# Cross attention on plain float32 keys and queries of a head pair, scores in two row halves

### Which function is being tuned?

```python
heads, dim_head = (16, 64)
x = layer_norm(x, ln_m_g, ln_m_b)          # context, (4, 512, 128)
lat = layer_norm(latents, ln_l_g, ln_l_b)  # (4, 256, 128)
q = lat @ Wq
kv_input = jnp.concatenate([x, lat], axis=1)
k, v = jnp.split(kv_input @ Wkv, 2, axis=-1)
q, k, v = (split_heads(q), split_heads(k), split_heads(v))
dots = jnp.einsum('bhid,bhjd->bhij', q, k) * dim_head ** (-0.5)
attn = jax.nn.softmax(dots, axis=-1)
out = jnp.einsum('bhij,bhjd->bhid', attn, v)
return out.transpose(0, 2, 1, 3).reshape(b, m, 1024) @ Wout
```

### Which lines change?

Keys and queries of a pair of heads are now computed plainly (two matmul groups for each batch) and stored in float32 with the two heads in the two halves of the rows (`xkq`); products of weights, splits and the high and low parts go. A unit is now one query tile of one batch, for both heads: its score matmuls are float32 on 64 rows, alternating between the two halves, into four banks. The maxima of both heads follow, then both exponentials. VectorE copies out two of three groups of transposes and ScalarE one; the weighted sum of a batch is done in two parts in two units.

```diff
-    "q": [("wqT", XP * D), ("wkT", XP * D)],
+    "q": [("wkq", (XP + 1) * 2 * P)],
...
-        kv_high = sb("kv_high", [P, B, KEYS], f32r)
-        kv_low = sb("kv_low", [P, B, KEYS], f32r)
+        sb("over_moments", [P, 2 * B * KEYS])
...
+        xkq = sb("xkq", [P, 2, KEYS + T])
...
-        xq_high = sb("xq_high", [P, 2, T], f32r)
-        xq_low = sb("xq_low", [P, 2, T], f32r)
...
             def cross_operands():
-                pe.wait_ge(loaded["q"], 16)
-                for h in range(XH):
-                    r = slice(XD * (h % 2), XD * (h % 2) + XD)
-                    c = slice((h // 2) * D, (h // 2 + 1) * D)
-                    bk, s = 2 + 2 * (h % 2) + h // 8, (h // 2) % 4
-                    last = mm(bank[bk][:, s * P:(s + 1) * P], col("q", "wqT")[r, c], col("q", "wkT")[r, c],
-                              start=True, stop=True)
-                    if s == 3:
-                        last.then_inc(prep_psum, 1)
...
-                def queries(it, u):
-                    pe.wait_ge(sx["acur_ready"], it * 2 + u % 2 + 1)
-                    mm(bank[6][:, T:2 * T], acur[:, u % 2, :], kvT[:, u // 2, S2:KEYS], start=True, stop=True)\
-                        .then_inc(sx["q_psum"], 1)
+                def keys_queries(it, b, half):
+                    pe.wait_ge(sx["acur_ready"], it + 1)
+                    if half == 0:
+                        last = mm(bank[7][:, :], acur[:, 0, :], kvT[:, b, 0:S2], start=True, stop=True)
+                    else:
+                        for k in range(2):
+                            last = mm(bank[7][:, k * T:(k + 1) * T], acur[:, k, :], kvT[:, b, S2:KEYS], start=True, stop=True)
+                    last.then_inc(sx["kq_psum"], 1)
...
-                def scores(u, half):
+                def scores(b, t):
                     for c in range(2):
-                        out, tile, keys = bank[2 * half + c][:, 0:W], slice(half * P, (half + 1) * P), slice(c * W, (c + 1) * W)
-                        mm(out, xq_high[:, u % 2, tile], kv_high[:, u // 2, keys], start=True, stop=False)
-                        mm(out, xq_high[:, u % 2, tile], kv_low[:, u // 2, keys], start=False, stop=False)
-                        last = mm(out, xq_low[:, u % 2, tile], kv_high[:, u // 2, keys], start=False, stop=True)
-                    last.then_inc(sx["score_psum"], 1)
...
+                        for a in range(2):
+                            rows = slice(XD * a, XD * (a + 1))
+                            last = mm(bank[2 * a + c][:, 0:W], xkq[rows, b % 2, KEYS + t * P:KEYS + (t + 1) * P],
+                                      xkq[rows, b % 2, c * W:(c + 1) * W], start=True, stop=True)
                             if c:
-                                pe.wait_ge(sx["pT_act"], m * 2)
-                            else:
-                                pe.wait_ge(sx["pT_dve"], m)
-                        for i in range(2):
+                                last.then_inc(sx["score_psum"], 1)
...
+                def transposed(m, u, c, first=False):
+                    if c == 0:
+                        pe.wait_ge(sx["exp_done"], m * 2 + 2)
+                        if not first:
+                            pe.wait_ge(sx["pT_dve"], m * 2)
+                    if c == 1 and not first:
+                        pe.wait_ge(sx["pT_act"], m)
+                    if c == 2:
+                        pe.wait_ge(sx["pT_dve"], m * 2 + 1)
...
+                def weighted(p, b, half):
+                    if half == 0:
+                        pe.wait_ge(sx["pT_dve"], p * 4 + 4)
+                        pe.wait_ge(sx["pT_act"], p * 2 + 2)
+                        pe.wait_ge(sx["y_done"], p + 1)
+                    pT_of = xpT[:, b % 2, :, :].rearrange("p t (k a q) -> p t k a q", k=KT, a=2)
+                    for kt in range(3 * half, 3 * half + 3):
...
+                keys_queries(0, 0, 0)
+                pe.wait_ge(sx["kq_ready"], 1)
+                keys_queries(0, 0, 1)
+                pe.wait_ge(sx["kq_ready"], 2)
+                values(0, 0, 0)
+                pe.wait_ge(sx["v_ready"], 1)
+                values(0, 0, 1)
...
                 def body(it, prev, cur):
                     for u in range(8):
                         n, b, odd = it * 8 + u, u // 2, u % 2
-                        weigh = odd and (prev or u > 1)
                         behind = (prev and u == 0) or (cur and u)
+                        first = not prev and u == 1
+                        begin = odd and (prev or u > 1)
+                        end = not odd and (prev or u > 2)
                         if cur:
-                            pe.wait_ge(sx["q_ready"], n + 1)
+                            pe.wait_ge(sx["kq_ready"], it * 8 + 2 * b + 2)
                             if prev or u:
-                                pe.wait_ge(sx["exp_done"], n * 2 - 1)
-                            if not prev and not odd:
-                                pe.wait_ge(sx["kv_split"], b + 1)
-                            scores(u, 0)
-                            if odd:
-                                queries(it + (u + 1) // 8, (u + 1) % 8)
+                                pe.wait_ge(sx["exp_done"], n * 2)
+                            scores(b, odd)
                             pe.wait_ge(sx["v_ready"], n + 2)
+                            keys_queries(it + (b + 1) // 4, (b + 1) % 4, odd)
+                        if behind:
+                            transposed(n - 1, (u - 1) % 8, 0, first)
+                            transposed(n - 1, (u - 1) % 8, 1, first)
+                        if begin:
+                            weighted(it * 4 + b - 1, (b - 1) % 4, 0)
+                        if end:
+                            weighted(it * 4 + b - 2, (b - 2) % 4, 1)
+                            factors(it * 4 + b - 2)
+                        if behind:
+                            transposed(n - 1, (u - 1) % 8, 2)
+                        if cur:
+                            pe.wait_ge(sx["kq_ready"], n + 3)
                             values(it + (b + 1) // 4, (b + 1) % 4, odd)
-                        if behind:
-                            transposed(n - 1, (u - 1) % 8, (0, 1), first=(not prev and u == 1))
-                        if cur:
-                            if not odd:
-                                if prev or u >= 4:
-                                    pe.wait_ge(sx["rb_ready"], it * 4 + b - 1)
-                                    pe.wait_ge(sx["y_done"], it * 4 + b)
-                                queries(it, u + 1)
-                            if prev or u:
-                                pe.wait_ge(sx["exp_done"], n * 2)
-                            scores(u, 1)
-                        if weigh:
-                            if cur:
-                                pe.wait_ge(sx["q_ready"], n + 2)
-                            weighted(it * 4 + b - 1, (b - 1) % 4)
-                        if behind:
-                            transposed(n - 1, (u - 1) % 8, (2,))
-                        if weigh:
-                            factors(it * 4 + b - 1)
...
-                act.wait_ge(sx["q_psum"], 1)
-                activation(xq_high[:, 0, :], bank[6][:, T:2 * T], ACT.Copy).then_inc(sx["q_high"], 1)
-                act.wait_ge(prep_act, 13)
-                act.wait_ge(sx["zT_act"], 1)
-                for b in range(B):
-                    if b == 2:
-                        act.wait_ge(sx["zT_dve"], 1)
-                    activation(kv_high[:, b, :], kvT[:, b, :], ACT.Copy).then_inc(sx["kv_high"], 1)
...
             def cross_units():
                 def body(it, prev, cur):
                     for u in range(8):
                         n, b, odd = it * 8 + u, u // 2, u % 2
-                        behind = (prev and u == 0) or (cur and u)
                         if cur:
-                            if odd:
-                                queries(n, u)
-                            exponentials(it, n, u, 0, prev)
-                        if behind:
-                            evacuate(n - 1, (u - 1) % 8, 0)
-                        if cur:
-                            if not odd:
-                                queries(n, u)
-                            exponentials(it, n, u, 1, prev)
-                        if behind:
-                            evacuate(n - 1, (u - 1) % 8, 2)
-                        if odd and (prev or u > 1):
-                            act.wait_ge(sx["rb_psum"], it * 4 + b)
+                            keys_queries(n + 3, (b + 1) % 4, odd)
+                            exponentials(n, u, 0, prev)
+                            exponentials(n, u, 1, prev)
+                        if not odd and (prev or u > 2):
+                            act.wait_ge(sx["rb_psum"], it * 4 + b - 1)
                             activation(xrb[:, :], bank[6][:, T:2 * T], ACT.Copy).then_inc(sx["rb_ready"], 1)
-                        if not cur and u == 1:
```

(182 more changed lines are left out.)

### What did one profiled run look like?

The page is one execution under the profiler, slowest core; times in us unless marked ns, Lnnn a source line. Parts: engine busy times, 40 slices in busy tenths (PEclk is TensorE's granted clock), DMA queues, the critical chain, the costliest instruction groups (busy, mean ns, idle before and its releaser), DMA issues.

```text
span 987.6 us, 21520 instructions
## 1 busy us (share of the span) xinstructions
PE 908.2 (92%) x6712; PEld 744.7 (75%) x6712; DVE 619.6 (63%) x1689; ACT 527.0 (53%) x1526; POOL 239.3 (24%) x457
## 2 busy tenths in 40 slices
PE   5899979999999999999999799999799698887788
PEld 3677768888888888888888767777698476666565
DVE  4788756655556565666666368886644676666463
ACT  1577745555555555555555056775445376666131
POOL 3443220000000000000000243331165577775110
PEclk9999999999999999999999989999899899999885
DMA  7000000000000000000000300000312000000000
GB/s 275 1 1 0 0 1 1 2 1 1 0 0 0 0 0 0 0 0 0 0 0 0 110 1 1 0 0 1 107 38 65 1 1 0 0 0 1 21 1 22
DMA packets 9399, 16.15 MB, mean 16 GB/s; under 512 B 816, under 2 KB 5040, under 8 KB 8976
## 3 DMA queue, kind: packets, MB, share of 16 engines
q1 hardware_dynamic: 8400, 13.68, 4.1%
q0 software_dynamic: 960, 1.97, 0.9%
HBM read 13.61 MB, written 2.03 MB: 16 GB/s over the span
## 4 chain that ended last, share of the span: by engine, by line
PE 77%; ACT 7%; DVE 6%; issue 5%; POOL 2%; DMA 1%; ACTq 1%; DVEq 1%; POOLq 0%; SPq 0%
PE psum L549 10%; PE psum L681 9%; PE psum L693 9%; PE psum L569 5%; PE psum L661 5%; PE psum L663 4%; PE psum L662 4%; PE psum L653 4%; ACT arena L1048 4%; PE psum L646 3%; PE psum L587 3%; PE psum L621 2%; PE psum L762 1%; PE psum L593 1%; PE psum L840 1%
## 5 line engine op out<-in xcount | busy, mean ns | idle before, releaser
L1489 DVE TENSOR_REDUCE xnegmax<-psum 128x1 f32<-128x768 f32 x128 | 122.3, 956 | 138.8 <-PE psum L663 138.6
L1152 ACT ACTIVATE arena<-psum,xnegmax 128x768 f32<-128x768 f32 x128 | 115.4, 902 | 138.6 <-DVE xnegmax L1489 97.5
L549 PE MATMUL psum<-arena 128*128 (+2 forms) x768 | 186.2, 358 | 0.9 <-ACT arena L1051 0.3
L1836 POOL TENSOR_TENSOR arena<-arena,pack_a 128x256 f32 (+1 forms) x192 | 117.1, 612 | 137.5 <-PE psum L549 63.5
L1051 ACT ACTIVATE arena<-psum,arena 128x256 f32<-128x256 f32 (+1 forms) x256 | 112.1, 444 | 61.5 <-DVE arena L1359 28.3
L549 PEld LDWEIGHTS psum<-arena 128*128 128x128 f32 x768 | 121.9, 192 | 9.1 <-issue 2.7
L569 PE MATMUL psum<-pack_a,arena 128*128 128x128 f32 x704 | 110.2, 277 | 19.9 <-ACT arena L1058 14.0
L569 PEld LDWEIGHTS psum<-pack_a,arena 128*128 128x128 f32 x704 | 80.7, 142 | 39.7 <-ACT arena L1058 15.6
L681 PE MATMUL psum<-pack_a,arena 128*128 128x128 f32 x768 | 106.8, 275 | 0.2 <-ACT arena L1143 0.2
L661 PE MATMUL psum<-kv_high,xq_high 128*128 128x384 f32 x256 | 101.3, 396 | 1.9 <-DVE kv_low L1484 1.6
L1882 POOL COPY acur<-A_all 128x128 f32 (+1 forms) x18 | 5.2, 292 | 387.3 <-PE psum L646 387.3
(11 more groups left out here) (284 smaller groups left out, 1622.3 us busy)
## 6 DMA issues: line engine op xcount, KB each, us to landing
w1all<-in_w SPq DMA_DIRECT2D x1, 2048.0 KB, 9.9
arena<-in_w SPq DMA_DIRECT2D x1, 2048.0 KB, 9.6
pack_v<-in_pack_v SPq DMA_DIRECT2D x1, 1088.0 KB, 9.6
pack_l<-in_pack_l SPq DMA_DIRECT2D x1, 1079.5 KB, 12.9
pack_q<-in_pack_q SPq DMA_DIRECT2D x1, 1024.0 KB, 7.5
pack_f<-in_pack_f SPq DMA_DIRECT2D x1, 684.0 KB, 10.8
pack_a<-in_pack_a SPq DMA_DIRECT2D x1, 649.0 KB, 5.9
pack_b<-in_pack_b SPq DMA_DIRECT2D x1, 578.0 KB, 9.2
```

The costliest lines, as they stand in the source:

```text
L549: last = mm(bank[j][:, u * T:u * T + keys], qm[:, j, u * P:(u + 1) * P], kT[:, bass.ds(b * T, keys)], start=True, stop=not a.causal)
L1152: activation(xprob[:, u % 2, half * KEYS:(half + 1) * KEYS].rearrange("p (c w) -> p c w", c=2), src, ACT.Exp, bias=xnegmax[:, u % 2, half: ...
L1489: v.tensor_reduce(xnegmax[:, u % 2, half:half + 1], banks_pair(half), AX.XY, ALU.max, negate=True)\
L1836: pool.tensor_tensor(qm[:, j, :], qT[:, bass.ds(b * T, T)], headmask[:, bass.ds(g * HG + j, 1)].broadcast_to([P, T]), ALU.mult)\
```

### How long did it take before?

| what | value |
| --- | --- |
| median of 3 runs | 979.08 us (979.07 to 980.67) |
| the profiled execution's own time | 989.44 us |
| its span | 987.6 us |
| PE busy | 908.2 us (92%) |
| DVE busy, ACT busy | 619.6 us (63%), 527.0 us (53%) |
| granted TensorE clock, mean over the span | 0.964 |
| granted TensorE clock, 250 to 400 us | 1.00 |
| maximum (L1489), exponential (L1152): mean of one | 0.956 us, 0.902 us |

### Did it help?

The edit cost 1.2% of the run time.

The changed kernel takes 992.85 us (median of 9 runs, 990.02 to 994.48) against 980.52 us for the one before (median of 10): 12.3 us slower, where 20 us faster was forecast. Over all these runs the ratio is 1.0119 (95% interval 1.0103 to 1.0136).

A forecast was written before the change was run, and what follows sets the result against it. TensorE was taken to bound the cross stage: a period falling from 12.37 to 11.75 us saves 0.62, times 32 is 20 us, with nothing for the preparation. 979 minus 20 gives 959 us, between 943 and 973 in 8 of 10 cases.

The forecast's parts named there:

- The saving in the loop: Cross stage: each period falls from 12.37 to 11.75 us, 0.62 saved, times 32 periods is 20 us.
- The two row halves run together: Cross-stage scores: eight float32 matmuls per batch take 2.6 us overlapped, not 5.1 in a line; 2.8 taken, saving 1.4.
- The cycle of two maxima and two exponentials stays hidden: Cross loop: score banks return some 3.7 us after the scores, behind which TensorE has 4.4 us of other work.
- A period (one batch of a pair of heads) of 11.75 us: Cross loop on TensorE: about 11.35 us of work, with scores at 2.8 and keys adding 0.85, plus 0.4 of waits.
- The preparation: "I count nothing": Ahead of the cross loop: the key split goes, a chain of keys, queries and copies comes; counted as nothing.
- The strongest other way: Cross-stage scores: halves don't overlap, a period costs 13.7 to 13.9 us, time near 1025 us; any slower result got 0.12.

### Why was the prediction wrong?

The forecast was 959 us, 20 us less than before; the kernel became 12.3 us slower (980.5 to 992.85 us). **The saving in the loop never came, and the main cause of the slowdown is TensorE's clock at the start of the cross stage.**

The change removes 16 small matmuls, 2 us of TensorE work, that nothing in the new scheme needs. With matmuls of their shape put back, their results unused, the kernel took 984.4 us; with TensorE's waits in that place filled by useless matmuls instead it took 986.1 us; in the profiles of both the granted clock stayed at 1.00 there, where the changed kernel's was 0.50 for most of 139 to 163 us.

The stretch from the last projection of the attention ahead to the last weighted sum of the cross stage is 12.1 us longer than before (433.6 against 421.5 us) and divides so:

- About 7.2 us are the clock: 3.8 up to the first scores and 3.5 in the first two units, against the run with the matmuls put back.
- 1.4 us are the longer chain of keys, queries and copies ahead of the first scores (20.0 us with a full clock, 18.6 before).
- About 0.6 us lie between the first scores and the first weighted sum.
- 2.9 us are the way from the first weighted sum to the last (174.91 to 562.07 us against 167.56 to 551.78): 31 periods longer by 0.08 us, which is 2.5, and the loop's ends.

The miss of the forecast divides otherwise. Of the 33.9 us between 959 and 992.85, about 23 are the loop, 32 periods of 12.47 us where 11.75 was forecast; about 9 are the preparation and the first units, which the forecast put at nothing; 1.5 are the kernel before, which took 980.5 us here and not 979.

Point by point:

- *The two row halves run together.* Right. Doing the scores twice added 1.29 us for each eight instructions; one after the other they would take 2.56, worked out from 0.43 us for 256 columns.
- *The cycle of two maxima and two exponentials stays hidden.* Right: the exponentials end 1.1 us ahead of the scores that wait for them, and with most of the key matmul left out a period fell by 0.69 us, which it couldn't have done behind that cycle.
- *A period (one batch of a pair of heads) of 11.75 us, with 2.8 us of scores and 0.4 us of waits.* Wrong; it is 12.47. The instructions were sized well: by starts in a row, scores fell from 4.24 to 2.58 us, keys and queries rose from 0.86 to 1.71, and values, transposes, weighted sum and factors stay at 6.8, so the pieces fell from 11.9 to 11.1. The step that failed is the allowance for the rest: 0.4 us of waits and 0.2 for an uneven end of the scores, where 1.37 us are left over, with no idle time of TensorE in the profile. They fit the ends of groups. A group is a row of matmuls of one kind; one on half arrays uses 64 of TensorE's rows or columns for each matmul. Before, a period had one such group (the weighted sum); now it has four (two of scores, two of weighted sums). A run that cut both halves of the weighted sum in two lengthened a period by 0.30 us for each group more, one that cut the scores by 0.35: four groups at these prices are 1.3 us. By this estimate, going from one group to four takes back about 1.0 us, more than the 0.8 us that the pieces save; the 0.1 to 0.2 us that the rest before (about 0.5 us) held beyond its one group nearly even it out. That half arrays are what costs, and not any change of the kind of matmul, isn't shown. The Trainium skill, on the page "TensorEngine Tiling (Array Packing)", section Key Properties, says that changing the tiling mode drains TensorE. The traces fit that and give a price of going in and out; a drain as such they don't show.
- *The preparation: "I count nothing".* Wrong, and the larger part of the slowdown. The sum counted the steps that went and came at nothing, and didn't ask what keeps TensorE's clock up on the way into a row of dependent steps; with matmuls like the removed ones put back, it stayed up. The removed work wasn't a saving, either: without it TensorE waited longer for VectorE, and with it put back the keys started no later (13.97 us after the projection, 14.43 without it). The trace of before has a dip there already, with a clock of 0.85 and 0.81 in the two windows from 145 to 155 us; the prediction's sum has no term for it. The Trainium skill, on the page "TensorE: Matmul & The Clock Gate", Part 1, names a half rate of 1.2 GHz and a full rate of 2.4 GHz as the two states to be seen. The traces agree: the windows show 0.50 and 1.00, and other values where a window holds a change.
- *The strongest other way, that the halves don't overlap and the time ends near 1025 us.* Not what happened; of the two things that did, neither was named.

Still open: why 2 us of work at 132.7 to 134.7 us keep the clock up through 20 sparse microseconds behind it. That they do is shown in a profile and in the times. In the changed kernel TensorE did nothing but transposes from 132 to 142 us, with waits between, and its clock fell at about 139 us; whether it is the kind of work, its amount or the waits that tells, the runs don't separate.

### What carries over to other kernels?

As an estimate from these runs, price a group of float32 matmuls on half arrays by its instructions plus about 0.3 us for going in and out, and count the groups: splitting one, or replacing whole-array groups by shorter ones on half arrays, can give back all that the overlap saves. Before removing TensorE work ahead of a chain of short dependent steps, look at the granted clock of that stretch: here work that nothing needed kept it up, and a dip there already was a warning. A sum by pieces should state its remainder before (12.37 of which 11.9 were pieces) and say which part of it the change multiplies.

### What did the runs show of the hardware?

- Float32 matmuls of 384 columns on 64 rows, alternating between the two halves, run at 1.29 us for eight instructions, half of the 2.56 us that the same columns would cost in a line (worked out from 0.43 us for 256 columns).
- One more group on half arrays, put between whole-array transposes, cost 0.30 us (64 columns of the array) to 0.35 us (64 rows) over its instructions, about half of it ahead of its first start.
- Half clock stayed on with TensorE far from idle: after it had fallen at about 139 us, TensorE was busy 4.35 of 5 us at 0.50 from 150 to 155 us, with matmuls that take about twice as long there. With the matmuls put back it was busy 2.85 of 5 us from 140 to 145 us and kept 1.00.
